# A loop over groups of four tiles against 32 tiles written out, in a fused layer-norm, recurrence and ternary-FFN block

**Trace summary.** The page is one execution under the profiler, slowest core; times in us unless marked ns, Lnnn a source line. Parts: engine busy times, 40 slices in busy tenths (PEclk is TensorE's granted clock), DMA queues, the critical chain, the costliest instruction groups (busy, mean ns, idle before and its releaser), DMA issues.

```text
span 809.8 us, 15704 instructions
## 1 busy us (share of the span) xinstructions
PE 771.3 (95%) x4512; PEld 675.3 (83%) x4512; DVE 618.1 (76%) x1134; ACT 568.9 (70%) x968; POOL 222.8 (28%) x721
## 2 busy tenths in 40 slices
PE   2889999999989999899998999989998999999996
PEld 2678888888878888788887888878887888888885
DVE  4778878878777878687886787687877787787763
ACT  3557876777776777587776778767777777777774
POOL 4243222233312233322223322133331323333000
PEclk9999999999999999999999999999999999999999
DMA  9104444333434433345432434434343443433211
GB/s 257 47 26 105 104 131 131 105 105 105 124 86 130 116 91 109 90 113 130 130 106 79 128 95 113 130 97 111 104 124 84 130 129 93 113 108 88 69 53 53
DMA packets 97208, 85.87 MB, mean 106 GB/s; under 512 B 7153, under 2 KB 88833, under 8 KB 97153
## 3 DMA queue, kind: packets, MB, share of 16 engines
q1 hardware_dynamic: 95232, 84.76, 38.9%
q10 hardware_dynamic: 1920, 0.54, 0.3%
HBM read 52.77 MB, written 32.51 MB: 105 GB/s over the span
## 4 chain that ended last, share of the span: by engine, by line
PE 86%; issue 6%; DVE 5%; POOL 1%; ACT 1%; DVEq 0%; ACTq 0%; SPq 0%
PE bank L912 27%; PE bank L904 26%; PE bank L839 16%; PE bank L905 7%; PE bank L893 6%; PE bank L874 1%; DVE s_seq L664 1%; PE bank L873 1%; DVE stats L598 1%; PE bank L883 1%; PE bank L884 1%; DVE xT_l L639 1%; DVE q_l L681 1%; ACT r_buf L497 1%; PE bank L962 0%
## 5 line engine op out<-in xcount | busy, mean ns | idle before, releaser
L497 ACT ACTIVATE r_buf<-bank,s 128x512 f32<-128x512 f32 x256 | 174.6, 682 | 150.3 <-PE bank L905 145.2
L912 PE MATMUL bank<-tern,q_h 128*128 128x256 f32 x1024 | 251.9, 281 | 0.9 <-DVE q_l L681 0.9
L912 PE MATMUL bank<-tern,q_l 128*128 128x256 f32 x1024 | 250.6, 279 | 0.0
L681 DVE TENSOR_TENSOR q_l<-q_buf,q_h 128x512 fp32r<-128x512 f32 x256 | 173.1, 687 | 47.2 <-ACT q_h L506 43.5
L904 PE MATMUL bank<-xT_h,tern 128*128 128x512 f32 x512 | 202.0, 395 | 0.4 <-ACT low_st L549 0.4
L912 PEld LDWEIGHTS bank<-tern,q_h 128*128 128x128 f32 x1024 | 192.7, 188 | 11.4 <-DVE q_l L681 1.1
L904 PE MATMUL bank<-xT_l,tern 128*128 128x512 f32 x512 | 202.1, 395 | 0.0
L912 PEld LDWEIGHTS bank<-tern,q_l 128*128 128x128 f32 x1024 | 192.3, 188 | 9.9
L503 ACT ACTIVATE q_buf<-r_buf 128x512 f32<-128x512 f32 x256 | 162.0, 633 | 12.0
L402 POOL TENSOR_TENSOR mean<-stats 128x4 f32<-128x4 f32 x32 | 8.9, 278 | 411.5 <-DVE stats L598 405.0
L904 PEld LDWEIGHTS bank<-xT_h,tern 128*128 128x128 f32 x512 | 96.2, 188 | 14.1 <-ACT low_st L549 0.8
(11 more groups left out here) (140 smaller groups left out, 1210.9 us busy)
## 6 DMA issues: line engine op xcount, KB each, us to landing
xbuf<-L_attn_x SPq DMA_DIRECT2D x128, 128.0 KB, 4.0
xres<-L_attn_x SPq DMA_DIRECT2D x32, 512.0 KB, 4.6
out<-obuf SPq DMA_DIRECT2D x31, 512.0 KB, 3.2
turned<-xblk SPq DMA_DIRECT2D x120, 128.0 KB, 2.5
xT<-turned SPq DMA_DIRECT2D x30, 512.0 KB, 4.4
wfc_nat<-L_ffn_w_fc SPq DMA_DIRECT2D x1, 1024.0 KB, 10.2
wpj_nat<-L_ffn_w_proj SPq DMA_DIRECT2D x1, 1024.0 KB, 10.1
wu_nat<-L_attn_W_U SPq DMA_DIRECT2D x1, 512.0 KB, 6.8
```

The lines of the kernel that those rows point to most:

```text
L497: act.activation(r_buf[:, h % 2, :], p_bank[h % 2][:, :], ACT.Relu, scale=s1[:, h:h + 1]).then_inc(r_done, 1)
L681: dve.tensor_tensor(q_l[:, h % QR, :], q_buf[:, h % QR, :], q_h[:, h % QR, :], ALU.subtract).then_inc(ql_done, 1)
L912: ins = pe.matmul(dst, m[:, h % QR, c * P:(c + 1) * P], tern2[:, h, :], start=False, stop=(h == H - 1 and m is q_l), skip_group_check=True)
```

**Starting point.**

| | before |
|---|---|
| time, median of 3 (lowest, highest) | 811.88 us (808.55, 812.59) |
| profiled execution: time; span | 811.62 us; 809.8 us |
| TensorE busy (PE) | 771.3 us, 95% |
| VectorE (DVE), ScalarE (ACT), GpSimd (POOL) busy | 618.1 us (76%), 568.9 us (70%), 222.8 us (28%) |
| chain that ended last | PE 86%, issue 6%, DVE 5% |
| all transfers | 85.87 MB, mean 106 GB/s |
| the two instruction queues, q14 and q8 | 42 packets, 0.34 MB and 14 packets, 0.23 MB |

**Reference program.**

```python
xn = layernorm(x)                                  # rows of D = 256
# attention branch (P = 128, PR = 64)
t    = (einsum(xn, W_U) * W_V).sum(-1) + xn @ W_toP
lam  = sigmoid(sigmoid(xn @ W_F) @ W_lam)
s[n] = lam[n] * s[n-1] + (t @ B_mat)[n]            # along the sequence
attn = (t + s @ C_mat) @ W_fromP
# feed-forward branch (hidden 1024, rank 16)
h    = xn @ ternary(w_fc).T * scale1 + gate * (xn @ v.T @ fast_b.T @ u.T)
ffn  = (relu(h) ** 2) @ ternary(w_proj).T * scale2
out  = x + attn + ffn
```

**Change tried.**

`run_tiles` no longer makes a loop: it calls the tile body 32 times, with the tile number a constant, for each of the five engines. The tile body itself is not touched.

```diff
--- before.py
+++ after.py
@@ -37,7 +37,6 @@
 P = 128
 TOK = 512
 CH = TOK // P
-UNROLL = 4
 LAG = 2
 ACT_CASTS = (1, 3, 4, 5, 7)
 DVE_CASTS = tuple(n for n in range(8) if n not in ACT_CASTS)
@@ -70,7 +69,7 @@
     TPS = T // TOK
     KD = D // P
     H = HID // P
-    assert (KD, H, CH, TPS) == (2, 8, 4, 2) and PR == 64 and 4 * R == P - PR and NT % UNROLL == 0
+    assert (KD, H, CH, TPS) == (2, 8, 4, 2) and PR == 64 and 4 * R == P - PR
 
     x_t = x.rearrange("b t d -> (b t) d").rearrange("(n c p) d -> n p c d", c=CH, p=P)
     x_n = x.rearrange("b t d -> (b t) d").rearrange("(n a c s) d -> n a s c d", a=4, c=CH, s=32)
@@ -279,15 +278,10 @@
 
         block = ctx.enter_context(nc.Block())
 
-        def run_tiles(eng, tile_steps):
-
-            for i in range(UNROLL):
+        def run_tiles(tile_steps):
+
+            for i in range(NT):
                 tile_steps(i, i)
-            with eng.Fori(1, NT // UNROLL - 1) as turn:
-                for k in range(UNROLL):
-                    tile_steps(turn * UNROLL + k, k)
-            for k in range(UNROLL):
-                tile_steps(NT - UNROLL + k, k)
 
         def turned_by_pe(i):
 
@@ -360,7 +354,7 @@
                     return
                 load_x(i + 4, k % 2)
 
-            run_tiles(sp, tile_steps)
+            run_tiles(tile_steps)
             for j in range(2):
                 sp.wait_ge(added, 2 * NT - 1 + j)
                 cs = slice(2 * j, 2 * j + 2)
@@ -434,7 +428,7 @@
                 if not (isinstance(i, int) and i + 2 >= NT):
                     moments_of(i + 2)
 
-            run_tiles(pool, tile_steps)
+            run_tiles(tile_steps)
 
 
         @block.scalar
@@ -578,7 +572,7 @@
                     if h == 4 and not last:
                         z_high(i + 1, k + 1)
 
-            run_tiles(act, tile_steps)
+            run_tiles(tile_steps)
 
 
         @block.vector
@@ -824,7 +818,7 @@
                     if not (first and h == 0):
                         split_q(i, h)
 
-            run_tiles(dve, tile_steps)
+            run_tiles(tile_steps)
             y_scaled(NT - 1)
             add_residual(NT - 1, NT - 1)
 
@@ -1020,7 +1014,7 @@
                     if h == 7 and not last:
                         c_product(i + 1)
 
-            run_tiles(pe, tile_steps)
+            run_tiles(tile_steps)
             for h in range(H - LAG, H):
                 project(NT - 1, h)
```

**Forecast.** The prediction took TensorE to bound the kernel: 10.9 us of waits plus 2.8 us of slower products behind them, 13.7 us off 811.9, gave 798.2 us, with 795.8 to 801.5 us for 8 times in 10.

**Outcome.** Run time went down by 1.7%.

With all 32 tiles written out the kernel takes 797.68 us (median of four executions; 797.17 to 798.06) against 812.18 us before (four executions, one more than in the table above; 808.55 to 812.59): a ratio of 0.9833, 95% interval 0.9806 to 0.986. The profiled execution has a span of 795.4 us against 809.8 us, 14.4 us less.

A forecast was written before the change was run, and what follows sets the result against it.

The forecast's parts named there:

- VectorE's next instructions have to be fetched again: At the loop's jump back: refetching stops VectorE before a turn's first statistics, five times, about 4.5 us each, 22.7 us.
- Six turns have five jumps: In the tile loop: VectorE's five gaps match the five jumps back; loop entry and end show none.
- 10.9 us of waits and 2.8 us behind them, 13.7 us together: TensorE at the gate product: five waits, 10.9 us, then twelve slower products, 1.75 us once and four times 0.26 us.
- The register arithmetic lies on engines with slack: In the loop's turns: register arithmetic also goes with the change, but lies on engines with slack; no saving counted.
- The instruction queues move about 1.5 MB: Two instruction queues: 12 tile bodies become 32, so 0.57 MB becomes about 1.5 MB, beside 86 MB of other transfers.
- The other side: straight programs outrun their fetches, 851 us: In 24 formerly looped tiles: 4.5 us fetch gaps, costing TensorE 2.2 us each, 39 us more; chance of slower 0.03.

**Why the prediction was right.**

**The main cause.** The loop cost about 14 us because VectorE's jump back, five times in the run, made it fetch its program again. It stood still for about 4.5 us each time (22.7 us in all), so its part of the next tile's turned input, the low part, came late, and TensorE, which sets the end, waited 10.9 us for it and lost 2.8 us more behind the waits. Written out, there are no jumps: 797.68 us against 812.18 us. That it is VectorE was shown by halves: with VectorE alone in the loop the kernel took 811.44 us, with VectorE alone written out 799.3 us. That it is the fetch and not the bare jump I conclude from a turn of two tiles instead of four: eleven jumps on every engine, no instruction packets between 172 and 701 us, no gap, 798.7 us.

**"VectorE's next instructions have to be fetched again."** Right. The trace before records the jump itself: VectorE's next instruction comes 4.85 to 5.05 us after it, that of the other four engines, which jump as well, after 0.17 to 0.32 us. It also has five packets of instructions, of 8 KB each, in each turn behind a jump at the same places, the first two inside the gap (at the first jump they start 1.2 and 1.7 us after it opens, and the second is in 2.7 us after). What happens in the 1.9 us from there to the next statistics instruction no record shows. The records show both sides: about 4.5 us of standstill where packets come at VectorE's jump, and none at the eleven jumps of the two-tile turn, where no packet comes and its program goes on after 0.31 to 0.35 us. That the engine waits for these packets is what I conclude from the two; no record says so itself.

**"Six turns have five jumps."** Right, and the prediction took every jump of VectorE to cost. The runs show it for longer turns alone: at VectorE's jumps with 294 instructions in a turn packets came and it stood still, at those with 150 neither. ScalarE went on 0.26 to 0.30 us after the jumps of its four-tile turn, with 271. Nor does the number of instructions alone decide it across engines: in a kernel with twelve tiles in a turn SyncE's program, with 297 instructions in a turn, went on 0.32 us after its jump. Whether it is the engine, the number or where the turn lies in the program was not tried and stays open.

**10.9 us of waits and 2.8 us behind them, 13.7 us together.** Right in both terms: the waits are gone from the list, and TensorE's busy time fell from 771.3 to 768.5 us. Of the 2.8 us about 1.5 us is the clock, all of it behind the first gap: there the granted clock was 0.50 from 241.2 to 244.6 us (0.67 over the stretch of 242 to 246 us), and the twelve products behind the gap (those of the gate and of `uz`) took 4.55 us, against 3.06 to 3.07 us behind each of the four later gaps, with the clock at 1.00 (3.06 and 3.07 us with VectorE alone in the loop). That 3.06 us is 0.26 us over the 2.80 us of a tile without a gap is not the clock but the start after a standstill, as the records of the single products show. Without a gap each product is recorded as 0.40 us long and begins 0.16 us before the one ahead of it ends. The first product behind a gap has none ahead to overlap with, and it takes 0.50 us instead of 0.40: 0.16 + 0.10 us. The remaining 0.7 us of the 14.4 us by which the profiled execution got shorter lies elsewhere, 0.4 us of it in a load at the start whose wait varies as much between kernels.

**The register arithmetic lies on engines with slack.** Right: with registers in 24 tiles and two tiles in a turn the profiled execution took 796.0 us from first to last instruction, against 795.4 us written out.

**The instruction queues move about 1.5 MB.** Wrong, without effect on the sum. They moved 0.88 MB. The estimate scaled the 0.57 MB of before by 32 to 12 tile bodies, as if each instruction of before had been fetched once and all belonged to tiles; but 25 of the 42 packets on the queue of VectorE, ScalarE, GpSimd and SyncE came behind the five jumps. TensorE's queue did grow, from 0.23 to 0.59 MB. The other four engines' queue shrank, from 0.34 to 0.29 MB: the 25 packets behind VectorE's jumps are 0.20 MB that no longer come.

**The other side: straight programs outrun their fetches, 851 us.** It did not happen. TensorE has no gap from 121 to 718 us, and its instruction queue delivers 16 KB every 14.8 to 24.4 us, in 0.9 to 1.4 us each.

**What to carry to other kernels.**

An engine with "issue" idle time at the head of every turn but the first may be held by its jump, as VectorE was here, even if it has slack on the page: look how long after the jump its next instruction starts, and ask who waits for its first results in the turn. Compare the instruction packets of the turns with those of straight stretches; if they come at the jump, write the tiles out on that engine alone (799.3 us here) or shorten the turn until no packets come (798.7 us with two tiles). A longer turn has fewer jumps, but can put a dearer one on the engine that sets the end: one jump of a twelve-tile turn cost 7.2 us against the two-tile turn.

**What the runs showed of the hardware.**

- From the start of a jump back to the next instruction of the same engine's program 0.17 to 0.35 us passed where no instruction packet came in that time, and 2.74 to 5.52 us where packets did: VectorE's jumps with four tiles in a turn (4.51 to 5.05 us) and those of TensorE, VectorE, ScalarE and GpSimd with twelve.
- The loop of four tiles fetched more than straight code on the queue of the other four engines: 0.34 MB against 0.29 MB written out, and 0.11 MB with a turn of two tiles.
- In the kernel before, TensorE took five jumps of a turn of 618 program instructions without a packet on q8 (552 of them are matmuls, each of which is recorded as a weight load and a product). With 1,850 a packet came 2.78 us after the start of the jump, and it stood still for 4.45 us.
- A wait of TensorE of about 2.2 us was followed by a granted clock of 0.67 in the next whole stretch at the first gap of the loop, and of 1.00 after each of the four later ones. TensorE was busy without a gap before all five; why only the first lowered the clock stays open.
